# Feed-forward product of a gated cross-attention block by Strassen's algorithm on 2x2 blocks, in two passes over k

**Profiler page.** The page is one execution under the profiler, slowest core; times in us unless marked ns, Lnnn a source line. Parts: engine busy times, 40 slices in busy tenths (PEclk is TensorE's granted clock), DMA queues, the critical chain, the costliest instruction groups (busy, mean ns, idle before and its releaser), DMA issues.

```text
span 2394.9 us, 28578 instructions
## 1 busy us (share of the span) xinstructions
PE 2342.1 (98%) x10976; PEld 1090.9 (46%) x10976; DVE 1162.9 (49%) x2300; ACT 765.5 (32%) x1365; POOL 344.3 (14%) x251
## 2 busy tenths in 40 slices
PE   4999999999999999899999999999999999999999
PEld 2444444444444444454444444444444444444444
DVE  4777777777777677472322323232322323232320
ACT  3777777677776675340000000000000000000000
POOL 1112111211112112010110101010110101010110
PEclk7999999999999999999999999999999999999999
DMA  4777877777777956652221313122221313122210
GB/s 131 168 169 183 177 176 179 175 184 177 173 168 172 197 132 185 197 176 66 82 77 64 95 53 103 54 95 62 81 77 64 93 53 104 54 95 62 71 53 36
DMA packets 371213, 282.31 MB, mean 118 GB/s; under 512 B 295728, under 2 KB 296752, under 8 KB 362800
## 3 DMA queue, kind: packets, MB, share of 16 engines
q1 hardware_dynamic: 366512, 264.31, 42.0%
q10 hardware_dynamic: 4608, 16.78, 2.8%
HBM read 113.25 MB, written 67.11 MB: 75 GB/s over the span
## 4 chain that ended last, share of the span: by engine, by line
PE 58%; DVE 0%; SPq 0%; DMA 0%; issue 0%; ACT 0%; POOL 0%
PE ps_f L1119 18%; PE ps_f L1120 18%; PE ps_f L1121 18%; PE ps_w L1098 2%; PE ps_w L1095 1%; SPq L908 0%; DVE stats L994 0%; DVE wl L1044 0%; DMA u<-u2t 0%; DVE u L1012 0%; DVE u2t L1024 0%; DVE xring L1038 0%; DVE u2t L1029 0%; ACT wh L966 0%; ACT u2t L973 0%
## 5 line engine op out<-in xcount | busy, mean ns | idle before, releaser
L1119 PE MATMUL ps_f<-wh,u2t 128*128 128x512 f16 x2048 | 776.2, 379 | 2.0 <-DVE u2t L1029 2.0
L1121 PE MATMUL ps_f<-wh,u2t 128*128 128x512 f16 x2048 | 776.2, 379 | 0.0
L1120 PE MATMUL ps_f<-wl,u2t 128*128 128x512 f16 x2048 | 776.2, 379 | 0.0
L973 ACT ACTIVATE u2t<-u 128x512 f16<-128x512 f32 x128 | 70.3, 618 | 1196.7 <-DMA u<-u2t 1196.7
L1038 DVE SCALAR_TENSOR_TENSOR xring<-ps_f,a_ffn,xring 128x512 f32<-128x512 f32 x128 | 96.0, 750 | 669.1 <-PE ps_f L1121 668.3
L720 PE MATMUL ps_s<-pt,vh 128*128 128x512 f16 x1024 | 307.6, 382 | 9.3 <-issue 7.4
L1119 PEld LDWEIGHTS ps_f<-wh,u2t 128*128 128x128 f16 x2048 | 200.4, 98 | 244.4 <-issue 2.8
L1121 PEld LDWEIGHTS ps_f<-wh,u2t 128*128 128x128 f16 x2048 | 200.4, 98 | 241.6
L1120 PEld LDWEIGHTS ps_f<-wl,u2t 128*128 128x128 f16 x2048 | 200.4, 98 | 241.5
L430 ACT ACTIVATE pf<-ps_e,nbias,e_scale 128x512 f32<-128x512 f32 x256 | 199.0, 777 | 191.9 <-DVE nbias L574 191.9
L349 POOL TENSOR_TENSOR ul<-u,uh 128x512 f16<-128x512 f32 x128 | 154.9, 1213 | 641.1 <-ACT uh L411 553.5
(11 more groups left out here) (113 smaller groups left out, 1999.9 us busy)
## 6 DMA issues: line engine op xcount, KB each, us to landing
xb<-in_x SPq DMA_DIRECT2D x64, 512.0 KB, 5.3
x_scratch<-xb SPq DMA_DIRECT2D x64, 512.0 KB, 4.3
xring<-x_scratch SPq DMA_DIRECT2D x32, 1024.0 KB, 5.3
u<-u2t SPq DMA_DIRECT2D x512, 64.0 KB, 2.0
out<-xring SPq DMA_DIRECT2D x31, 1024.0 KB, 3.9
wscan<-in_L_ffn_W ACTq DMA_DIRECT2D x32, 512.0 KB, 4.2
xring<-in_L_ffn_W SPq DMA_DIRECT2D x12, 1024.0 KB, 5.2
ctxr<-in_ctx SPq DMA_DIRECT2D x16, 512.0 KB, 4.7
```

Source lines behind the costliest of these rows:

```text
L973: nc.scalar.activation(split_part(r, 0, k), rows_part(k), ACT.Copy).then_inc(s_u2h, 1)
L1119: nc.tensor.matmul(ps_f[oc][:, :], hi, wh[:, n, :], start=kt == 0, stop=False)
L1120: nc.tensor.matmul(ps_f[oc][:, :], hi, wl[:, n, :], start=False, stop=False)
L1121: ins = nc.tensor.matmul(ps_f[oc][:, :], lo, wh[:, n, :], start=False, stop=kt == KT - 1)
```

**Old kernel.**

| | us |
|---|---|
| median of 3 runs | 2397.74 (2396.88 to 2398.97) |
| the profiled execution's own time | 2396.64 |
| its span in the profile | 2394.9 |
| TensorE matmul busy | 2342.1 (98%) |
| VectorE / ScalarE / GpSimd busy | 1162.9 / 765.5 / 344.3 |
| first product of stage 2 starts, last eviction starts | 1065.07, 2391.35 |

**Computes.**

```python
# x [16, 256, 2048], ctx [16, 256, 512], W [2048, 2048], bias [2048], lora_A [8, 16, 2048], lora_B [8, 2048, 16]
x = x + tanh(g_xattn) * xattn(layernorm(x), ctx, Wq, Wk, Wv, Wskip)       # stage 1
h    = einsum('bsd,nrd->nbsr', u, lora_A)                                 # u = layernorm(x): stage 2
lora = einsum('nbsr,nor->bso', h, lora_B * (2.0 * lora_weights)[:, None, None])
x = x + tanh(g_ffn) * (einsum('bsd,od->bso', u, W) + bias + lora)
```

**Patch.** Stage 2 is computed by Strassen's algorithm (Winograd's variant). The 256 rows of a batch are two row blocks, the 2048 outputs two column blocks, and the 2048 k are taken in two passes of two k blocks of 512: per pass and batch (a "job", 32 in all) 7 products of a 128x512 operand with a 512x1024 operand take the place of 8. A product is two PSUM banks of 4 k-tiles with 3 fp16 matmuls each: 168 matmuls for a job. Each pass first prepares the seven weight operands of its half of W, in 8 "quads" of 4 units; sums and differences of weight blocks are made by VectorE in fp32 and split by ScalarE and GpSimd. The row operands are sums that GpSimd makes; they are split by ScalarE and VectorE and transposed by DMA as fp16 from `un` to `uc`. The result is accumulated in SBUF (`xr`, two slots): loaded from x1 in the first pass and stored to a new scratch array, loaded from there in the second pass and stored to the output. ScalarE issues these loads and stores. The bias is added in the second pass. Mean and variance are found in the first pass, from the accumulator's rows, and kept. Two power-of-two scales become smaller (U2_EXP 8, W_EXP 12). In stage 1, VectorE also finds the mean and variance of the first batch of x1, and the LoRA inputs get buffers of their own. The diff, cut to its core (the lines taken away are those of stage 2 above):

```diff
...
+            NP = 7
+            HK = 4
+            JOBS = 2 * B
+            EV = 2 * NP
+            BANK = ("a", "b", "c", "d", "a", "b", "c")
+            CHAIN = {0: (0, 0), 2: (0, 1), 4: (1, 1), 6: (1, 0)}
+            DIRECT = {1: ((0, 0, 1),), 3: ((1, 1, -1), (0, 1, -1)), 5: ((0, 1, -1),)}
+            LO_ORDER = (0, 1, 3, 2, 4, 6, 5)
+            SLOT = (0, 1, 2, 3, 0, 1, 2)
...
+            def ev_of(job, i, h):
+                return EV * job + {1: 1 + h, 2: 3 + h, 3: 6 + 2 * h, 4: 9 + h, 5: 11 + h, 6: 13 + h}[i]
+            def add_of(job, i, h):
+                return 8 * job + i + h + 1
...
                 @block.sync
+                    def turn(job, ops, slots, los, done):
+                        sp.wait_ge(s_ulo, NP * job + los)
+                        if job >= 2:
+                            sp.wait_ge(s_prod, EV * (job - 1))
+                        if job in (1, B + 1):
+                            sp.wait_ge(s_tlo, 32 * (job // B + 1))
+                        sp.dma_start_transpose(
+                            out=uc[:, job % 2, ops, :, :, :].rearrange("p o h k n -> p (o h k) n"),
+                            in_=un[:, slots, :, :].rearrange("p o h c -> p (o h c)")).then_inc(s_ut[done], 16)
...
+                    for job in range(JOBS):
+                        if job == B:
+                            load_w_pair(sp, 5)
+                            sp.wait_ge(s_unit, 32 + 8)
+                            load_w_pair(sp, 6)
+                            sp.wait_ge(s_unit, 32 + 16)
+                            load_w_pair(sp, 7)
+                            sp.wait_ge(s_unit, 32 + 32)
+                            sp.dma_start(biasg[:, :], bias.rearrange("(a n) -> a n", a=1).to_broadcast([P, O])
+                                         ).then_inc(s_bias_in, 16)
+                        if 0 < job < JOBS - 1:
+                            load_xh(job + 1)
+                        if job == B - 1:
+                            for r in range(CT):
+                                sp.wait_ge(s_stored[job % 2 ^ 1][r], 16 * (B // 2))
+                            load_w_pair(sp, 4)
+                        if job + 1 < JOBS:
+                            turn_x(job + 1)
+                            turn_y(job + 1)
...
                 @block.gpsimd
+                    def t_low(q, n):
+                        k, h = q % HK, q // HK % 2
+                        i, s = ((3, q % 2), (4, 2), (2, 3), (6, 4))[n]
+                        pool.wait_ge(s_whi, NP * q + (3, 4, 6, 7)[n])
+                        dst = wc[:, i, :, k, CH * h:CH * (h + 1)]
+                        nc.gpsimd.tensor_tensor(dst[:, 1, :], tmp[:, s, :], dst[:, 0, :], ALU.subtract).then_inc(s_tlo, 1)
...
+                    def add_run(job, i):
+                        r = CHAIN[i][0]
+                        for h in range(2):
+                            if i == 0:
+                                pool.wait_ge(s_run0, 2 * job + h + 1)
+                            else:
+                                pool.wait_ge(s_ev, ev_of(job, i, h))
+                            if h == 0:
+                                pool.wait_ge(s_acc_in[job % 2][r], 16 * (job // 2 + 1))
+                            if h == 0 and job >= B and i in (2, 6):
+                                pool.wait_ge(s_bias, 4 * (job - B) + {2: 1, 6: 2}[i])
+                            o = region(job, CHAIN[i], h)
+                            nc.gpsimd.tensor_tensor(o, o, run[:, h, :], ALU.add).then_inc(s_add, 1)
...
+                    def add_bias(job, r, oi):
+                        pool.wait_ge(s_acc_in[job % 2][r], 16 * (job // 2 + 1))
...
+                        cols = slice(1024 * oi, 1024 * oi + 1024)
+                        nc.gpsimd.tensor_tensor(xr[:, job % 2, r, cols], xr[:, job % 2, r, cols], biasg[:, cols],
+                                                ALU.add).then_inc(s_bias, 1)
+                    for job in range(B):
+                        add_run(job, 0)
+                        add_run(job, 2)
+                        if job + 1 < B:
+                            rstd2_of(job + 1)
+                        else:
+                            first_sums(job + 1)
+                            second_sum(job + 1)
+                            last_sum(job + 1)
+                        add_run(job, 4)
+                        if job + 1 < B:
+                            first_sums(job + 1)
+                            second_sum(job + 1)
+                            last_sum(job + 1)
...
                 @block.scalar
+                    def b_high(q, i, bank, unit):
+                        k, h = q % HK, q // HK % 2
+                        act.wait_ge(s_unit, 4 * q + unit)
+                        nc.scalar.activation(wc[:, i, 0, k, CH * h:CH * (h + 1)], banks[SETS[q % 2][bank]][:, :],
+                                             ACT.Copy, scale=fscale[:, 0:1]).then_inc(s_whi, 1)
+                    def t_high(q, n):
+                        k, h = q % HK, q // HK % 2
+                        i, s = ((3, q % 2), (4, 2), (2, 3), (6, 4))[n]
+                        act.wait_ge(s_tmp, 4 * q + n + 1)
+                        nc.scalar.activation(wc[:, i, 0, k, CH * h:CH * (h + 1)], tmp[:, s, :], ACT.Copy
+                                             ).then_inc(s_whi, 1)
+                    def w_quad(q):
+                        w_copy(q)
+                        b_high(q, 0, 1, 2)
+                        b_high(q, 5, 2, 3)
+                        t_high(q, 0)
+                        t_high(q, 1)
+                        b_high(q, 1, 3, 4)
+                        t_high(q, 2)
+                        t_high(q, 3)
...
+                    def u_high(job, i):
+                        if i in (0, 1, 6):
+                            act.wait_ge(s_norm, 2 * job + 2)
+                        else:
+                            act.wait_ge(s_sum, 4 * job + {2: 3, 3: 1, 4: 2, 5: 4}[i])
+                        if i in (4, 5):
+                            act.wait_ge(s_ut[0], 16 * (job + 1))
+                        elif i == 6:
+                            act.wait_ge(s_ut[1], 16 * (job + 1))
+                        elif job > 0:
+                            act.wait_ge(s_ut[{0: 2, 1: 2, 2: 3, 3: 1}[i]], 16 * job)
+                        nc.scalar.activation(un[:, SLOT[i], 0, :], operand(i), ACT.Copy).then_inc(s_uhi, 1)
+                    def load_acc(job, r):
+                        p, b = divmod(job, B)
+                        if job >= 2:
+                            act.wait_ge(s_stored[job % 2][r], 16 * (job // 2))
+                        act.dma_start(xr[:, job % 2, r, :], (acc_tiles if p else x1_tiles)[b, r, :, :]
+                                     ).then_inc(s_acc_in[job % 2][r], 16)
+                    def store(job, r):
+                        p, b = divmod(job, B)
+                        if r == 0:
+                            act.wait_ge(s_ev, ev_of(job, 5, 1))
+                        else:
+                            act.wait_ge(s_add, add_of(job, 6, 1))
+                        if p:
+                            act.wait_ge(s_bias, 4 * b + 3 + r)
+                        act.dma_start((out_tiles if p else acc_tiles)[b, r, :, :], xr[:, job % 2, r, :]
+                                     ).then_inc(s_stored[job % 2][r], 16)
...
+                            for h in range(2):
+                                start_run(job, h)
+                            if b == 0:
+                                act.wait_ge(s_unit, 32 * (p + 1))
+                            if job + 1 < JOBS and job + 1 != B:
+                                for r in range(CT):
+                                    load_acc(job + 1, r)
+                            if job + 1 < JOBS:
+                                for i in LO_ORDER:
+                                    u_high(job + 1, i)
+                            for r in range(CT):
+                                store(job, r)
...
                 @block.vector
+                        if n == 2:
+                            dve.wait_ge(s_tmp, 4 * q + 1)
+                        if n == 3:
+                            dve.wait_ge(s_tmp, 4 * q + 3)
+                        nc.vector.scalar_tensor_tensor(
+                            out=tmp[:, s, :], in0=banks[SETS[q % 2][bank]][:, :], scalar=fscale[:, 0:1], in1=sub,
+                            op0=ALU.mult, op1=ALU.add if n == 2 else ALU.subtract).then_inc(s_tmp, 1)
...
+                    def w_quad(q):
+                        t_make(q, 0)
+                        b_low(q, 0, 1, 1)
+                        t_make(q, 1)
+                        t_make(q, 2)
+                        b_low(q, 5, 2, 2)
+                        t_make(q, 3)
+                        b_low(q, 1, 3, 5)
...
+                    def normalise(job):
+                        b = job % B
+                        dve.wait_ge(s_xh_in, 16 * (job + 1))
```

(204 more changed lines are left out.)

418 lines of the change are left out of this document (174 added, 244 removed).

**Outcome.** New time over old: 1.0288, so slower.

The kernel with the change takes 2466.32 us (2464.24 to 2471.05, 4 runs) against 2397.89 us before: ratio 1.0288, 95% interval 1.0270 to 1.0306. It is slower by 68 us, although it does 768 matmuls fewer. The profiled execution took 2467.9 us with a span of 2466.1 us.

| part of the span, us | before | after |
|---|---|---|
| up to the first weight unit | 977.3 | 985.0 |
| weight preparation | 87.8 | 59.8 + 54.1 |
| products | 1326.2 | first pass 780.5, second pass 580.3 |
| after the last product | 3.6 | 6.5 |

What follows compares the result with a forecast made beforehand. Stage 2 bound by TensorE: 975 start, 67 and 66 weight preparation, 1160 products, 24 late loads and 10 make 2302, less a few us overlap, plus 2 from span to time: 2298 us. Range: 2268 to 2350, 8 times in 10.

Steps and rivals of the forecast that it cites:

- what the products save: Stage 2 on TensorE: 5376 matmuls in place of 6144 take 1160 us, 166 us less.
- weight preparation: Stage 2, before each pass's products: 7 us a quad of four units, 67 plus 66 us, 133 in place of 90.
- the first job's operands, the end of the chain and the reload of W: Stage 2 weight preparation: items counted besides the eight quads of each pass, within its 67 and 66 us.
- The start of the stage: Stage 2 was to start at about 975 us, as before.
- the end: End of the kernel: the last 1 MB row block, stored whole, adds some 5 us.
- the stall in the first pass: First pass of stage 2: late loads eat the spare time; 1.5 us a job allowed, 24 us.
- the loop of that pass: First pass: store (3.9), reload (5.3), statistics, normalise, split, transpose (4.4); tight, with about 1 us to spare.
- The rival sentence: First pass: DMA parts (13.6 us) double, VectorE's order adds waits, 16 jobs stall 8 us each: 2402 us; chance of slower 0.05.

**Why the prediction was wrong.**

The prediction was 2298 us, faster by 100; the kernel took 2466, slower by 68.

**Right: what the products save.** It counted 5376 matmuls in place of 6144 and 166 us less. The second pass bears this out: 16 jobs in 580.3 us, 36.3 us each, as forecast, with VectorE, GpSimd, ScalarE and DMA all in time.

**Right in kind, too large: weight preparation.** It estimated 7 us for each group of four weight units and allowed 133 us for both passes; they took 59.8 and 54.1, 113.9, against 87.8 before. The groups took about 7.5 and 6.3 us; of the 21 us added for the first job's operands, the end of the chain and the reload of W, some 4 were taken. It took ScalarE and VectorE to wait for each other in turn; in the lines that it cites VectorE waits for ScalarE (33.2 us), but ScalarE for TensorE (48.0 us). The start of the stage came 7.7 us later and the end took 2.9 us more.

**Wrong: the stall in the first pass.** It saw the loop of that pass (store, reload, statistics, normalise, split, transpose), found about 1 us to spare and allowed 1.5 us a job, 24 us. Measured are 780.5 us against 580.3 for the same products, 200.2 us or 12.5 us a job. The step that failed is the price of this loop. It took the times of store (3.9 us), reload (5.3) and transpose (4.4) from lines where none was disturbed in this way, and added them as if they kept apart. It also counted one transpose, although the last eviction and the second store stand behind another. One turn of the loop in the trace, from one store of the second row block (1341.63) to the next (1390.65), takes 49.0 us: store and reload one after the other 24.2, where 9.2 had been put down; the statistics, up to the normalising, 5.9; normalising, splitting and the first transpose 11.2; and 7.7 for the way over the second transpose, the last eviction and GpSimd's sum to the next store. On TensorE that is 8.9 us of idle time in two stops, and by an estimate from its matmuls some 4 us for the lower clock behind them, for which the prediction had nothing.

**The main cause is that store, transpose and reload run into each other in the first pass, inside a loop that has no room for it.** The loads of the next accumulator start while the last transpose of a job and the store of the second row block are under way: a load then takes 16.6 us in the median and the transpose 20.3 to 24.1. With nothing but one more wait, which holds the loads back until that transpose has landed, and with it the store, the loads took 7.2 us, a job 43.5 instead of 49.7 us and the kernel 2369.63 us: 97 us faster, and faster than before the change. Taking the statistics from a tile at rest, so that they don't wait for the reload, is worth only 34 us by itself (2432.38 us), because TensorE then stands up to 12.4 us for a transpose. Both edits together gave 37.4 us a job and 2279.12 us, 187 us less, where the two gains added are 131: each hid part of the other. What is then left over the products is 1.1 us a job, but with the loop cut. With the loop whole and the loads held back a job still takes 7.2 us more than its products, that wait included; no run bears out the 1.5 us that had been allowed.

**It takes all three.** The same 0.5 MB transpose took 4.3 us with nothing beside it, 7.6 to 10.0 us with the store alone (loads held back), 7.9 to 12.9 us with the loads alone (evictions and stores put ahead of the last operands), and 20.3 to 24.1 us with both. Why both together cost more than the two added is not shown.

**The rival sentence had the mechanism.** It said that the DMA parts of the loop double under the stores and transposes beside them, that VectorE's fixed order adds its waits, and that each job stalls 8 us: 2402 us. The load tripled and the stall was 12.5 us. Its chance of 0.05 was too small for a loop said to have 1 us of 36 to spare. The part on VectorE's order is not shown by itself: the kernel with the last evictions and the stores put ahead took 2346.28 us, but its loads took 7.0 us as well, so how much is due to order alone stays open.

**Refuted rivals.** Operands prepared too late or too slowly: with the two edits together the preparation is where it was and TensorE waits at most 0.7 us for them. Too many bytes: the same bytes then moved at 188 GB/s, against 141.

**What to carry to other kernels.**

A DMA's time to landing depends on what is under way beside it (the same 1 MB load took 5.6 to 16.6 us here): before a row's time is put into a loop with little to spare, lay the issues of all queues on one time line and look for a bulk load that starts while a store and a transpose are still under way. Follow the loop through each engine's program order until it is back at its start, and add up all of it. Where transfers collide, holding the later one back can be faster than letting it go (97 us here). When a cut shows little, cut it together with the next suspect: two causes in one loop hide each other, and only the pair of cuts shows what each is worth.

**What the runs showed of the hardware that was not expected.**

A 1 MB load and a 0.5 MB DMA transpose that ran together, with a 1 MB store under way for part of the time, took 15.3 and 20.6 us, where 5.6 and 4.3 us are the medians in the second pass. Transpose and store without a load took 8.5 and 7.1 us; two loads and two transposes with no store under way took 6.5 and 8.6 us in the median. Between 1346 and 1357 us the DMA engines moved 137 GB/s, against 331 in the 7 us before, while transpose, load and the load of `u32n` were all waiting to land.

A stop of TensorE cost more than its length here. After the 4.94 us of idle time, and after the 3.97 us, the granted clock was

```profile
1361.80:1366.50 4.70, 4.69 (x15) 1.86 (x16) 0.90 (x3) 0.00 (x0) 0.00 (x0) 0.68 0.40 155
1383.00:1388.50 5.50, 5.50 (x14) 1.92 (x15) 1.65 (x3) 1.78 (x3) 1.00 (x1) 0.50 0.65 155
```

0.68 and 0.50, the latter the lower of its two levels (1.2 of 2.4 GHz) throughout: 14 matmuls in 5.50 us, where about 25 fit at the 0.216 us each of the second pass. By these counts the two stops cost about 4 us (an estimate: 1.5 and 2.5) on top of their 8.9 us of idle time.

VectorE's remainders (fp16 from fp32, two inputs in SBUF) took 0.684 us before (first line, 1060 to 1180 us) and 1.58 us in the second pass, beside GpSimd's sums (below the dots, 1900 to 2440 us):

```profile
L1029 DVE TENSOR_TENSOR u2t<-u,u2t 128x512 f16<-128x512 f32 x16 | 10.4, 684 | 29.0 <-ACT u2t L973 29.0
...
L1055 POOL TENSOR_TENSOR xr<-xr,bt 128x1024 f32<-128x1024 f32 x61 | 150.0, 2459 | 2.2
L1266 DVE TENSOR_TENSOR un<-u32n,un 128x512 f16<-128x512 f32 x90 | 140.5, 1584 | 6.3 <-ACT un L1147 4.1
...
L1277 DVE SCALAR_TENSOR_TENSOR run<-ps_c,a_ffn,run 128x512 f32<-128x512 f32 x61 | 45.5, 747 | 60.3 <-PE ps_c L1361 60.3
```

The evictions, with one input in PSUM, stayed at 0.75 us. The Trainium skill, "SBUF — State Buffer", section "SBUF: two separate sides", states that VectorE with two inputs in SBUF and GpSimd lock each other out of a shared pair of ports; this trace agrees. It cost nothing there: a job of the second pass still took 36.3 us.
